# Graph layer and mixture of experts on one core: finish of the first node tiles moved into the edge loop, first products issued ahead of the second tile's transposes

## What was changed

- Tiles 0 to 3 are divided, given the residual and normalized by VectorE inside items 103 to 109 of the edge loop (`finish`), tiles 0 and 1 also scaled into the feed-forward's input (items 110 and 111). The sums for the mixer's norm move to item 119. ScalarE takes the square root for the four tiles at item 107.
- Tiles 4 to 7 are divided and given the residual by GpSimd behind its last gather; tiles 8 to 24 by GpSimd at the start of `nodes_finish`.
- In `nodes_finish` TensorE's first transposes wait for nothing but the start of the block. The statistics of tiles 4 to 7 are taken before tile 3's step and turned into the scale one step later; the mixer's part is added to `acc` in `leave` and no longer ahead of the next tile's input; `w2l` is needed only by the first `down`, and made after tile 2's input.
- In `feed_forward`, for both users, TensorE does the first half of tile 0's `up` before it transposes tile 1.
- In `experts` VectorE makes the low parts of weight units 4 and 5 after the first split and not ahead of it; the later units are one place later in the steps.
- Buffers and semaphores are shared or moved to the outer scope, and `fb1` is loaded in setup.

```diff
+MINE, TAIL = 4, 8
+LAST_OF_FIRST = GROUPS + TAIL - 1
+FINISH_AT = GROUPS + MINE + 1
...
+def divided(nc, k, pool, i):
+
+    n = i - MINE
+    nc.gpsimd.tensor_tensor(head_rows(k, i, i + 1), head_rows(k, i, i + 1), head_scale(k, i, i + 1), ALU.mult).then_inc(k.s_over, 1)
+    pool.wait_ge(k.s_over, n + 1)
+    nc.gpsimd.tensor_tensor(k.agg[:, i, 0:D], k.agg[:, i, 0:D], k.side[:, i, :], ALU.add).then_inc(k.s_rows, 1)
...
+            pool.wait_ge(s_add, LAST_OF_FIRST)
+            pool.wait_ge(k.s_rden, 2)
+            for i in range(MINE, TAIL):
+                divided(nc, k, pool, i)
...
+            def finish(n):
+                lo, hi = 0, MINE
+                s = stats
+                if n == 0:
+                    nc.vector.reciprocal(k.rden[:, lo:hi], k.agg[:, lo:hi, D:ROW]).then_inc(k.s_rden, 1)
+                    dve.wait_ge(k.s_rden, 1)
+                    link(nc.vector.tensor_tensor(head_rows(k, lo, hi), head_rows(k, lo, hi), head_scale(k, lo, hi), ALU.mult))
+                if n == 1:
+                    link(nc.vector.tensor_tensor(k.agg[:, lo:hi, 0:D], k.agg[:, lo:hi, 0:D], k.side[:, lo:hi, :], ALU.add))
+                if n == 2:
+                    for i in range(lo, hi):
+                        m = nc.vector.bn_stats(stats[:, i, :], k.agg[:, i, 0:D])
+                    link(m)
+                if n == 3:
+                    nc.vector.tensor_tensor(st_b[:], s[:, :, 2], s[:, :, 5], ALU.add)
...
+                    nc.vector.tensor_scalar(var[:], st_b[:], 1.0 / D, EPS, ALU.mult, ALU.add).then_inc(s_first_var, 1)
+                if n == 5:
+                    nc.vector.reciprocal(k.rden[:, hi:TAIL], k.agg[:, hi:TAIL, D:ROW]).then_inc(k.s_rden, 1)
+                if n == 6:
+                    dve.wait_ge(s_first_root, 1)
+                    link(nc.vector.reciprocal(st_a[:], root[:]))
...
+                if n == MIX_AT + TILES + 5 - FINISH_AT:
+                    ms = k.mix_stats
+                    even, odd = k.mix_sq, zpart
+                    link(nc.vector.tensor_tensor(even[:], ms[:, :, 1], ms[:, :, 1], ALU.mult))
...
+                if n in (7, 8):
+                    i = n - 7
+                    to = k.first_xin[:, i, 0, :]
+                    link(nc.vector.scalar_tensor_tensor(out=to, in0=k.agg[:, i, 0:D], scalar=k.fin_mean[:, i:i + 1],
+                                                        in1=k.g2[:], op0=ALU.subtract, op1=ALU.mult))
+                    link(nc.vector.scalar_tensor_tensor(out=to, in0=to, scalar=k.fin_rstd[:, i:i + 1],
+                                                        in1=k.b2n[:], op0=ALU.mult, op1=ALU.add))
...
+                if i >= FINISH_AT:
+                    finish(i - FINISH_AT)
...
+                if i == FINISH_AT + 4:
+                    act.wait_ge(s_first_var, 1)
+                    nc.scalar.activation(root[:], var[:], ACT.Sqrt).then_inc(s_first_root, 1)
...
+            if q == 0 and halfway is not None:
+                halfway()
...
-        turn(pe, 1, 1)
-        up(pe, 0, 0, weights(pe, word(pe, 0))[OWN])
+        up(pe, 0, 0, weights(pe, word(pe, 0))[OWN], lambda: turn(pe, 1, 1))
...
         split_x(dve, 0, 0, w, OWN)
+        if aside is not None:
+            aside(0, 0)
         split_x(dve, 1, 1, w)
         before(2, 0)
         if aside is not None:
-            aside(0, 0)
+            aside(0, 1)
         split_h(dve, 0, 0)
         if aside is not None:
-            aside(0, 1)
+            aside(0, 2)
...
         def landed(pe, i, par):
-            pe.wait_ge(s_xin, i + 1)
-            if isinstance(i, int) and i == 2:
+            if not isinstance(i, int) or i >= 2:
+                pe.wait_ge(s_xin, i - 1)
+
+        def ready(pe, i, second):
+            if second and isinstance(i, int) and i == 0:
                 pe.wait_ge(s_w2l, 1)
...
-        batches = ((0, 3), (3, 8), (8, 16), (16, TILES))
-        spreads_at = (0, 3, 7, 13)
-        mine = batches[0][1]
...
+        batches = ((MINE, TAIL), (TAIL, 16), (16, TILES))
+        spreads_at = (3, 7, 13)
...
+            pool.wait_ge(k.s_rden, 3)
+            for i in range(TAIL, TILES):
+                divided(nc, k, pool, i)
...
-            rooted(0)
-            act.wait_ge(s_ss, 1)
-            nc.scalar.activation(norm[:], even[:], ACT.Sqrt).then_inc(s_norm, 1)
             act.wait_ge(k.s_raw2, 16)
             nc.scalar.copy(w.w2h[:], k.raw2).then_inc(s_w2h, 1)
-            act.wait_ge(s_b1, 16)
+            nc.scalar.activation(norm[:], k.mix_sq[:], ACT.Sqrt).then_inc(s_norm, 1)
...
-            lo, hi = batches[0]
-            nc.vector.reciprocal(rden[:, lo:hi], k.agg[:, lo:hi, D:ROW]).then_inc(s_rden, 1)
-            dve.wait_ge(s_rden, 1)
-            link(nc.vector.tensor_tensor(by_head(lo, hi), by_head(lo, hi), over_d(lo, hi), ALU.mult))
-            link(nc.vector.tensor_tensor(k.agg[:, lo:hi, 0:D], k.agg[:, lo:hi, 0:D], k.side[:, lo:hi, :], ALU.add))
-            spreads(0)
-            nc.vector.reciprocal(rden[:, hi:], k.agg[:, hi:, D:ROW]).then_inc(s_rden, 1)
-            ms = k.mix_stats
-            link(nc.vector.tensor_tensor(even[:], ms[:, :, 1], ms[:, :, 1], ALU.mult))
...
-            nc.vector.scalar_tensor_tensor(out=even[:], in0=even[:], scalar=D / 2.0, in1=odd[:], op0=ALU.mult,
-                                           op1=ALU.add).then_inc(s_ss, 1)
-            refined(0)
-
+            nc.vector.reciprocal(k.rden[:, TAIL:], k.agg[:, TAIL:, D:ROW]).then_inc(k.s_rden, 1)
...
             def before(i, par):
-                if i == 2:
-                    dve.wait_ge(s_w2h, 1)
-                    nc.vector.tensor_tensor(w.w2l[:], k.raw2, w.w2h[:], ALU.subtract).then_inc(s_w2l, 1)
+                if i < 2:
+                    return
+                if i == 3:
                     dve.wait_ge(s_norm, 1)
                     link(nc.vector.tensor_scalar(norm[:], norm[:], 1e-12, None, ALU.max))
                     link(nc.vector.reciprocal(norm[:], norm[:]))
                     link(nc.vector.tensor_scalar(norm[:], norm[:], float(D) ** 0.5, None, ALU.mult))
-                for c in range(1, len(batches)):
-                    if i == spreads_at[c]:
-                        dve.wait_ge(s_rows, batches[c][1] - mine)
-                        spreads(c)
+                for c in range(len(batches)):
                     if i == batches[c][0]:
                         refined(c)
-                if i >= 2:
-                    gathered(i - 2, par)
+                add_x(i - 2, par)
                 normed(i, par)
+                if i == 2:
+                    dve.wait_ge(s_w2h, 1)
+                    nc.vector.tensor_tensor(w.w2l[:], k.raw2, w.w2h[:], ALU.subtract).then_inc(s_w2l, 1)
+                for c in range(len(batches)):
+                    if i == spreads_at[c]:
+                        dve.wait_ge(k.s_rows, batches[c][1] - MINE)
+                        spreads(c)
 
             def leave(i, par, *_):
                 if i >= TILES - 2:
-                    gathered(i, par)
+                    add_x(i, par)
+                mix_in(i)
...
-                if i == 0:
-                    high(nc, k, act, AHEAD + SPARE_RAW)
-                elif AHEAD + SPARE_RAW + 2 * i < UNITS:
-                    high(nc, k, act, AHEAD + SPARE_RAW + 2 * i - 1)
-                    high(nc, k, act, AHEAD + SPARE_RAW + 2 * i)
+                for u in range(AHEAD + SPARE_RAW + 2 * (i - 1), min(AHEAD + SPARE_RAW + 2 * i, UNITS)):
+                    if i >= 1:
+                        high(nc, k, act, u)
...
-                    low(nc, k, dve, AHEAD + SPARE_RAW - 1 + half)
-                elif AHEAD + SPARE_RAW + 2 * i < UNITS:
-                    low(nc, k, dve, AHEAD + SPARE_RAW + 2 * i - 1 + half)
-            for u in range(AHEAD, AHEAD + SPARE_RAW - 1):
-                low(nc, k, dve, u)
+                u = AHEAD + half if i == 0 else AHEAD + SPARE_RAW + 2 * (i - 1) + half
+                if u < UNITS:
+                    low(nc, k, dve, u)
```

More of the change, by code:

```diff
@@ L184, in load_rows, with head_rows, head_scale @@
             ap=k.token_i[:, n:n + 1], axis=0)).then_inc(k.s_load[i % 2], 16)
+def head_rows(k, lo, hi):
+    return k.agg[:, lo:hi, 0:D].rearrange("p t (h d) -> p t h d", h=GH)
+def head_scale(k, lo, hi):
+    return k.rden[:, lo:hi, :].unsqueeze(3).to_broadcast([P, hi - lo, GH, GHD])
+def divided(nc, k, pool, i):
[3 more added lines that the diff above has]
+    nc.gpsimd.tensor_tensor(k.agg[:, i, 0:D], k.agg[:, i, 0:D], k.side[:, i, :], ALU.add).then_inc(k.s_rows, 1)
 def setup(nc, k, a):
@@ L275, in _ @@
             sp.wait_ge(s_tab, 16 * len(tables))
-            sp.wait_ge(s_rest, 16 * 14)
+            sp.wait_ge(s_rest, 16 * 15)
         @block.gpsimd
@@ L651, in graph_items @@
         s_w1h, s_w1l = sem("g_w1h"), sem("g_w1l")
+        s_first_var, s_first_root = sem("g_first_var"), sem("g_first_root")
+        stats = sb("first_stats", [P, MINE, 6])
```

(76 more changed lines are left out.)

21 lines of the change are left out of this document (5 added, 16 removed).

## The computation

```python
def reference(x, src, dst, ...):            # x (3125, 256), 50000 edges sorted by dst
    xn = _layernorm(x)
    x = x + gnn(xn, src, dst) + mix(xn)     # gnn: 8 heads of 32, softmax over a node's edges
    x = x + moe(_layernorm(x))              # 8 experts, the best 2 of each token, hidden width 1024
    return x

# the end of gnn, for every node:
agg = segment_sum(h[src] * ee) / denom      # per head; each node also has an edge to itself
out = layer_norm(agg + xn @ W_res + bias, ln2_g, ln2_b)
return out + gelu_tanh(out @ ffn_w1 + ffn_b1) @ ffn_w2 + ffn_b2

# the end of mix, for every node:
return rmsnorm(out @ w_out + b_out, g_out) + xn

# moe: y_e = gelu(xe @ W1[e] + b1[e]) @ W2[e] + b2[e], summed by the two shares of each token
```

## Where the time went without the edit

| stretch of the trace, us | what runs | PE busy, us | DVE busy, us | POOL busy, us | granted clock |
|---|---|---|---|---|---|
| 560 to 575 (15) | edge loop, last items | 11.47 | 13.24 | 11.38 | 0.91 |
| 575 to 590 (15) | edge loop, end | 11.83 | 9.25 | 3.99 | 0.98 |
| 590 to 600 (10) | `nodes_finish` begins | 0.00 | 9.11 | 3.35 | 0.64 |
| 600 to 610 (10) | its first steps | 5.13 | 8.88 | 9.61 | 0.68 |
| 610 to 620 (10) | | 7.37 | 7.41 | 9.53 | 0.83 |
| 620 to 630 (10) | | 3.34 | 9.33 | 9.45 | 0.68 |
| 640 to 650 (10) | its steady steps | 10.00 | 8.90 | 0.00 | 1.00 |
| 842 to 855 (13) | `experts` begins | 1.24 | 7.34 | 8.91 | 0.50 |
| 855 to 870 (15) | | 9.78 | 4.32 | 11.65 | 0.64 |
| 870 to 885 (15) | its steady steps | 15.00 | 13.35 | 5.84 | 1.00 |

### Profiler output for the unedited kernel

The page is one execution under the profiler, slowest core; times in us unless marked ns, Lnnn a source line. Parts: engine busy times, 40 slices in busy tenths (PEclk is TensorE's granted clock), DMA queues, the critical chain, the costliest instruction groups (busy, mean ns, idle before and its releaser), DMA issues. The chain is left out here.

```text
span 1233.7 us, 30391 instructions
## 1 busy us (share of the span) xinstructions
PE 982.9 (80%) x8472; PEld 839.1 (68%) x8473; DVE 841.2 (68%) x1807; ACT 666.0 (54%) x1826; POOL 687.8 (56%) x651
## 2 busy tenths in 40 slices
PE   5728898888677758877479997922999999999993
PEld 3517677777465645655378897911888999998982
DVE  5648786777787757777888886585786555555541
ACT  4527677676666655656356664420864444444440
POOL 2057777777667767776640000004578777777742
PEclk9859999999798888999789999555999999999997
DMA  5445555555555566664000000923653322333324
GB/s 167 139 120 158 159 155 159 159 159 159 142 146 156 159 177 169 174 165 131 1 2 0 0 0 6 368 102 129 181 134 60 49 47 47 51 51 47 46 31 126
DMA packets 78786, 136.70 MB, mean 111 GB/s; under 512 B 15778, under 2 KB 48748, under 8 KB 78496
## 3 DMA queue, kind: packets, MB, share of 16 engines
q0 software_dynamic: 33152, 69.83, 24.9%
q1 hardware_dynamic: 43104, 62.92, 15.9%
q10 hardware_dynamic: 2416, 2.62, 0.7%
HBM read 115.99 MB, written 22.53 MB: 112 GB/s over the span
## 5 line engine op out<-in xcount | busy, mean ns | idle before, releaser
L690 POOL DMA_INDIRECT rows<-table,src_i x384 | 372.7, 971 | 135.3 <-issue 110.0
L1002 PE MATMUL ps_sum<-wx,sel 128*128 128x264 f32 x976 | 268.0, 422 | 74.1 <-DVE wx L760 73.5
L1002 PEld LDWEIGHTS ps_sum<-wx,sel 128*128 128x128 f32 x976 | 188.7, 203 | 120.8 <-DVE wx L760 90.4
L883 ACT ACTIVATE sel<-iota_n,dst_e 128x128 f32 x488 | 155.7, 392 | 183.8 <-PE ps_sum L1002 163.7
L1182 ACT ACTIVATE e_hf<-e_ps_h,e_b 128x256 f32<-128x256 f32 x256 | 100.0, 473 | 148.2 <-PE e_ps_h L1131 148.2
L760 DVE TENSOR_TENSOR wx<-rows,ps_am 128x1024 f32<-128x1024 f32 x122 | 148.5, 1217 | 40.8 <-ACT ps_am L892 38.4
L1143 PE MATMUL e_ps_y<-w,e_hh 128*128 x1024 | 169.4, 273 | 0.0
L1131 PE MATMUL e_ps_h<-e_xh,w 128*128 128x256 bf16 x1024 | 160.7, 275 | 0.5 <-ACT e_hf L1182 0.5
L1777 POOL DMA_INDIRECT sums<-e_y,dest_i x64 | 110.3, 1723 | 71.2 <-DVE e_y L1846 57.3
L183 POOL DMA_INDIRECT xin_rows<-tokens,token_i x64 | 87.3, 1363 | 96.8 <-DVE token_i L1701 74.8
L1143 PE MATMUL e_ps_y<-w,e_hl 128*128 x512 | 139.6, 273 | 0.0
(11 more groups left out here) (348 smaller groups left out, 1885.1 us busy)
## 6 DMA issues: line engine op xcount, KB each, us to landing
dst_all<-dst_f SPq DMA_DIRECT2D x98, 256.0 KB
acc<-in_L_ffn_W_dram SPq DMA_DIRECT2D x12, 1024.0 KB, 6.1
rows<-table,src_i POOLq DMA_INDIRECT x392
w<-in_L_ffn_W_dram SPq DMA_DIRECT2D x4, 1024.0 KB, 9.4
tokens<-w SPq DMA_DIRECT2D x5, 640.0 KB, 9.2
sums<-acc SPq DMA_DIRECT2D x1, 3200.0 KB, 15.4
table<-agg SPq DMA_DIRECT2D x4, 660.0 KB, 4.2
acc<-in_x_dram SPq DMA_DIRECT2D x4, 640.0 KB, 9.6
```

Source lines behind the costliest of these rows:

```text
L690: nc.gpsimd.indirect_dma_start(rows[:, slot, j, :], None, k.table, bass.IndirectOffsetOnAxis(ap=k.src_i[:, j, g:g + 1], axis=0)).then_inc( ...
L883: m = nc.scalar.activation(sel[:, i % RING, j, :], k.iota_n[:, bass.ds(b * P, P)], ACT.Abs, scale=-1.0, bias=k.dst_e[:, j, bass.ds(g, 1)])
L1002: m = nc.tensor.matmul(ps_sum[i % 2][:], sel[:, s, j, :], wx[:, s, j, :], start=(j == 0), stop=(j == JG - 1))
```

## Expected

The prediction took the kernel to be bound by a hand-over where the change acts: TensorE waiting for VectorE's first tiles or for gathered rows. Its sum was 1235.5 - 14 + 3 - 3.5 = 1221 us, range 1212 to 1231.

## Timing with the edit

The kernel needs nearly the same time, 0.49% less.

The changed kernel took 1230.65 us (median of 10 runs, 1225.03 to 1234.11), the kernel before 1235.91 us (10 runs beside them, 1231.08 to 1242.20): ratio 0.9951, 95% interval 0.9934 to 0.9967. That is 5.3 us less (the forecast was 14.5 less). The profiled execution took 1231.01 us, its span is 1229.2 us against 1233.7.

A forecast was written before the change was run, and what follows sets the result against it.

The forecast's parts named there:

- The feed-forward of the nodes: Start of the node feed-forward: less idle time of TensorE behind VectorE's preparation of the first tiles, 14 us less.
- the first transposes: Node feed-forward, first tile: transposes start with the block, so the 11.24 us of TensorE idle time before them goes.
- the third tile's input: Node feed-forward, third tile: TensorE's wait shrinks from 4.08 to about 1.5 us, counted as 2.6.
- the fourth's: Node feed-forward, fourth tile: of 7.16 us about 5 stay, and about 1 comes one step later; counted as 1.
- The experts: Start of the experts: the first half product runs inside the 11.68 us wait for the second step's rows, 3.5 us less.
- The edge loop: Items 103 to 119: about 10 us of added VectorE work and two table loads, mostly absorbed by waits, 3 us more.
- The forecast's rival: Loop's last items: too little slack, loop ends 16 us later, no experts gain, 1238 us or more; no separate chance given.

## Review

### Why the gain was about a third of what was forecast

**Main cause.** The change brings forward VectorE's finish of the first four node tiles, from the start of the node feed-forward into the last 19 items of the edge loop. The idle time that it took away there was real, but the loop had too little room for the work: from item 102, the last before the new work, to the last item it took 80.9 us instead of 72.1, and its block ended another 2.2 us late. With that work and its square root left out of the loop, and all else as in the changed kernel, the distance was 70.6 us and the kernel took 1219.5 us instead of 1230.65: 11.1 us less by the medians, 8.5 by the ratios to the kernel before (0.9882 and 0.9951).

**The feed-forward of the nodes: forecast 14 us less, measured 13.0.** The forecast took 11.2 us for the first transposes, 2.6 for the third tile's input, and 1 net at the fourth's. In the traces the first product starts 1.8 us after the block's start instead of 13.3, the third tile's transposes wait 1.06 us instead of 4.08, the fourth's 5.99 instead of 7.16; 1.77 us ahead of the first product with the second weights are new. The last split of the stage comes 148.7 us after its start instead of 161.6. This step held.

**The experts: forecast 3.5 us less, measured 3.3 alone.** With only this part on the kernel before, the ratio was 0.9973 (0.9948 to 0.9997). Between the traces of before and after it is 5.2 us. The reason given (the first half product runs inside the wait for rows) was part of it; not foreseen was that the weight split had itself held up the gather of these rows, 5.31 us where it takes 0.95 alone, so that moving the split brings the second step's transposes 4 us earlier. The size held by luck: over seven traces with this part the stage was about 5 us shorter in four and at most 1.3 us in three, with TensorE's wait for the third step's rows at about 3 us in the four and about 8 in the three (3.09 in the changed kernel's trace, 7.59 with the part alone). The forecast's 3.5 lies between the two and is neither.

**The edge loop: forecast 3 us more, measured 14.6, of which 11.0 come with the new work. This step failed.** The forecast set about 10 us of new VectorE work against 8.7 us of waits for lists of edges and 3.4 us of waits for ScalarE, took most of it as absorbed while GpSimd's gathers set the pace, and charged 3 us for the rest. The pieces of the 14.6 us:

- 8.8 us from item 102 to item 121. VectorE's new work up to item 111 is about 8.6 us of durations; the delay at item 111 is 10.5 us. In two more traces with the same VectorE work, one with the division of tiles 4 to 7 moved and one without the table loads, it is 11.3 and 7.7. So little or none of it was absorbed while it ran. At the last item the delay in the three is 8.8, 9.2 and 5.7 us.
- Within these 8.8 us, the two table loads around the square root account for 1.6 to 3.8: with an absolute value in its place, items 107 to 121 took 52.8 us, and 54.4 to 56.6 in the four traces that have the loads. Leaving out the two wide instructions that divide and add (2.45 us) gave 1.9 to 2.3.
- 2.2 us at the block's end. GpSimd's division of four tiles stands behind its last gather, and its drain ran for 6.0 us after the last of them, until 605.1 us; VectorE had been through at 602.9. With that division moved into the next block VectorE's idle time there fell from 2.52 to 0.33 us, though the next stage became 2.4 us longer in that trace.
- 3.6 us were there at item 102, ahead of any new work in the loop. Items 1 to 102 took 420.6 to 425.6 us in eight traces, 3.1 of the 3.6 lie within that scatter, and the change has nothing to do with them so far as these runs can tell. Without them the two profiles would differ by about 8 us.

Why the waits did not help. First, the forecast counted them over the wrong stretch: 12.1 us of waits lie in 85 us of the loop, but the new work falls within items 103 to 111, and between items 102 and 111 VectorE had waited 4.7 us for lists and 2.0 for ScalarE, 6.7 us against 8.6 of work. Second, only a part of these waits came from elsewhere. The copy of ScalarE's that VectorE waits for stands in its queue behind masks; these wait for TensorE's sum (32.5 us before, 38.1 after), and the sum waits for VectorE's own weighing (15.4 and 25.2). When VectorE's work grew, the waits for that copy grew too (3.6 to 6.0 us, over 90 and 100 us). The waits for lists did come from elsewhere: SyncE's queue signals a group's list only behind the rows of the group before, and in 90 us of the kernel before it waited 62.0 us for gathered rows. These waits of VectorE's shrank, from 8.7 to 4.9 us.

The pace was the gathers', as the forecast had it. In the kernel before the last 50 of them ran one behind the other, 0.3 us apart, in 61.85 us, and with the work left out of the loop in 61.84. But a gather needs a place in the ring of four groups that VectorE has weighed. Once VectorE was behind by more than the ring hides, four gathers waited for weighing (1.96, 1.37, 3.83 and 1.56 us), some others ran longer beside VectorE's new instructions, and the 50 took 72.19 us. An engine that runs without a pause has nothing to make this good with: the gathers lost 10.3 us, and the last item came 8.8 us late. Over the traces the two go together: with the two wide instructions left out the gathers lost 5.3 us and the last item 6.9, with the statistics taken four times (4.2 us more work) 12.2 and 11.2, with all of the work left out of the loop the gathers lost nothing and the last item came 1.5 us earlier. The 4.2 us of statistics stood almost whole two items later, at item 107 (4.1 us more than with the same loop without them), and 1.3 of them at item 108, where the table loads held up the gathers anyway.

**The sum.** With the terms as measured in the traces, 1233.7 - 13.0 + 14.6 - 5.2 and 0.9 us less in the routing and at the end, is 1229.2, the span measured. With the forecast's own terms and the loop alone mis-sized by 11.6 us, 1221 becomes 1232.6. The forecast's rival, a loop late enough to eat the gain because VectorE falls behind and the ring holds up the gathers, was the right mechanism for most of what happened. 14.6 of its 16 us came, 3.6 of them without the new work. Its other part, GpSimd's dividing that slows VectorE's tail, came in another form: VectorE was not slowed, it waited 2.2 us for GpSimd's drain.

### What to carry to other kernels

Idle time of an engine inside a tightly coupled loop is not room until it is known where it lies and what the engine waits for. Count the waits in the items that get the new work, not in the whole loop; if the releaser depends on the engine's own last result, they grow with the work. When the sum is over, a ring of buffers hides the lateness for a few items, and then the engine that sets the pace is held up; if it runs without a pause, the time is lost. A cheap test is to repeat one harmless instruction there and read how far each later item moves, in more than one trace, since single items vary by 1.7 us here with the same code. Work placed behind the last instruction of an engine that drains slowly can move the block's end for all engines.

### What the runs showed of the hardware that was not expected

- GpSimd's drain at a block's end lasted until 6.0 us after its last instruction, whether that was a gather (580.21 to 586.2 us in the kernel before; 592.54 to 598.5 with the division after the loop) or an ordinary addition (599.13 to 605.1 in the changed kernel, 5.6 us after the last gather). VectorE's drain took 0.44 us.
- VectorE's instructions that read two tensors in SBUF held up an indirect gather, which reads its row numbers there, for about as long as they ran: a gather took 5.31 us beside 4.48 us of weight splitting, 1.96 us beside a 1.23 us multiplication in the loop, 0.95 us alone. Beside the weighing, which reads one tensor in SBUF and one in PSUM, it was not held up: in the kernel before the gather at 533.80 us ran wholly beside it and took 0.95 us. The Trainium skill, on the page "SBUF — State Buffer", section "Who interferes with whom", states that a VectorE instruction with two SBUF inputs contends with a GpSimd instruction that reads SBUF; the trace agrees. The same section adds that its probe showed `tensor_tensor` not stalling a DMA issued from GpSimd; for the indirect gathers here the measurement says otherwise, and it decides.
